# The last stage in four groups of two tiles, with one group's mixing between the feed-forward steps of another

### Which function is being tuned?

```python
x = x + _L0_xattn_ref(...); x = x + _L0_attn_ref(...); x = x + _L0_ffn_ref(...)   # each with a layer norm ahead
x = x + _L1_xattn_ref(ctx_1024, _layernorm(x), ...)
x = x + _L1_attn_ref(_layernorm(x), time_decay, time_first, time_mix, Wk, Wv, Wr, Wo)   # the last stage
x = x + _L1_ffn_ref(_layernorm(x), w1, b1, w2, b2)                                      # the last stage

def _L1_attn_ref(x, ...):                  # x: 16 sequences of 64 tokens, 128 wide
    xs = x shifted by one token, 0 ahead of the first
    xm = x * time_mix + xs * (1.0 - time_mix)
    k = jnp.exp(jnp.minimum(xm @ Wk.T, 60.0)); v = xm @ Wv.T; r = xm @ Wr.T
    # Wm[h, t, u]: 0 ahead of t, exp(time_first) at u == t, exp(-dec * (t - u - 1)) behind
    wkv = einsum('htu,buhd->bthd', Wm, k * v)
    sum_k = einsum('htu,buhd->bthd', Wm, k) + 1e-16
    return (jax.nn.sigmoid(r) * wkv / sum_k) @ Wo.T

def _L1_ffn_ref(x, w1, b1, w2, b2):        # w1: 128 x 512
    h = round_to_256ths(x @ w1 + b1)
    y = GELU, linear between 33 points a quarter apart on [-4, 4]; 0 below, h above
    return round_to_256ths(round_to_256ths(y) @ w2 + b2)
```

### Which lines change?

`rest_of_layer_1` is rewritten. The eight tiles become four groups of two, each group with SBUF buffers of its own, and the loop over rounds becomes straight code. Inside an iteration the order on every engine mixes two or three groups: VectorE, for example, does the decay scan of group n + 1 between the second layer norm and the feed-forward part of group n. The mix of a token with the one before it goes into the projection: the weights are scaled once by `mix` and by `unmix`, and each projection is two matmuls, one over the tokens and one over the shifted tokens, 256 columns wide. The sigmoid is written with Tanh, with the half put into the output weights. ScalarE exponentiates the keys ahead of their clamp, and computes keys times `first` plus the small constant. The clamps of the feed-forward part at -4 and 4 are gone, and its wide steps on GpSimd as well; each rounding to 256ths is one step that adds and subtracts a large constant. A one-element Gelu or Exp stands ahead of the steps that use that function. VectorE reads `x_tok` in place, and the classes and helpers used by the old code alone are removed.

```diff
+GROUPS = 4
+DUET = TOK_TILES // GROUPS
...
-        x = pair("x", [P, D])
-        xm1, xm = pair("xm1", [P, 2, SEQ]), pair("xm", [P, 2, SEQ])
...
+        xp, kv, past = each("xp", [P, SEQS, SEQ + 1]), each("kv", [P, 2 * SEQS, SEQ + 1]), each("past", [P, 2 * SEQS, SEQ + 1])
+        h, left, rest, g_left, g_right, val = (each(n, [P, FF_BLOCKS, WIDE]) for n in (
+            "h", "left", "rest", "g_left", "g_right", "val"))
+        h_ps = bank("h_ps", [P, 2, WIDE], 2)
...
+            def keys_gates_values(n):
+                pe.wait_ge(s.xp_done, n + 1)
+                now, before = xp[n][:, :, 1:SEQ + 1], xp[n][:, :, 0:SEQ]
+                if n > 0:
+                    pe.wait_ge(s.gated, n)
+                for i, w in ((0, 0), (1, 2)):
+                    nc.tensor.matmul(seqs(kr_ps, i), w_mix[:, w], now, start=True, stop=False)
+                    mm = nc.tensor.matmul(seqs(kr_ps, i), w_unmix[:, w], before, start=False, stop=True)
+                mm.then_inc(s.kr_done, 1)
+                if n > 0:
+                    pe.wait_ge(s.kv_done, n)
+                nc.tensor.matmul(seqs(v_ps, 0), w_mix[:, 1], now, start=True, stop=False)
+                nc.tensor.matmul(seqs(v_ps, 0), w_unmix[:, 1], before, start=False, stop=True).then_inc(s.v_done, 1)
...
+            def hide(n):
+                pe.wait_ge(s.b_norm, n + 1)
+                for t in range(DUET):
+                    tr = nc.tensor.transpose(turn2_ps[:, P * t:P * t + P], norm_b[n][:, t], ident)
+                tr.then_inc(s.turned2, 1)
+                pe.wait_ge(s.xn_copied, n + 1)
+                for m in range(FF_BLOCKS):
+                    if m % 2 == 0 and n > 0:
+                        pe.wait_ge(s.h_done, FF_BLOCKS * (n - 1) + m + 2)
+                    mm = nc.tensor.matmul(h_ps[m // 2][:, m % 2], w1[:, P * m:P * m + P], xn_t[n][:], start=True, stop=True)
+                    if m % 2 == 1:
+                        mm.then_inc(s.hidden, 1)
+            def sum_up(n):
+                if n > 0:
+                    pe.wait_ge(s.o_done, n)
+                for i in range(2):
+                    pe.wait_ge(s.val_rounded, 2 * n + i + 1)
+                    for t in range(DUET):
+                        for m in (2 * i, 2 * i + 1):
+                            mm = nc.tensor.matmul(out_rows[t], val[n][:, m, P * t:P * t + P], w2[:, m], start=(m == 0),
+                                                  stop=(m == FF_BLOCKS - 1))
+                mm.then_inc(s.final, 1)
...
+            tr.then_inc(s.raw_turned, 1)
+            pe.wait_ge(s.edges, 2 * GROUPS)
+            turn(0)
+            pe.wait_ge(s.w_mixed, 3)
+            keys_gates_values(0)
+            turn(1)
+            keys_gates_values(1)
+            turn(2)
+            project(0)
+            for n in groups:
+                hide(n)
+                if n < last:
+                    project(n + 1)
+                if n + 2 <= last:
+                    keys_gates_values(n + 2)
+                if n + 3 <= last:
+                    turn(n + 3)
+                sum_up(n)
...
+            def keys_and_gates(n):
+                act.wait_ge(s.kr_done, n + 1)
+                nc.scalar.activation(k_raw[n][:], seqs(kr_ps, 0), ACT.Exp).then_inc(s.k_exp, 1)
+                nc.scalar.activation(gate[n][:], seqs(kr_ps, 1), ACT.Tanh, scale=0.5).then_inc(s.gated, 1)
...
+            def hidden_rows(n):
+                act.wait_ge(s.turned2, n + 1)
+                nc.scalar.activation(xn_t[n][:], turn2_ps[:, 0:WIDE], ACT.Copy).then_inc(s.xn_copied, 1)
+                for m in range(FF_BLOCKS):
+                    act.wait_ge(s.hidden, 2 * n + m // 2 + 1)
+                    nc.scalar.activation(h[n][:, m], h_ps[m // 2][:, m % 2], ACT.Identity, bias=b1[:, m:m + 1]).then_inc(s.h_done, 1)
+            def curve(n, i):
+                blocks = slice(2 * i, 2 * i + 2)
+                act.wait_ge(s.left_done, 2 * n + i + 1)
+                nc.scalar.activation(g_left[n][:, blocks], left[n][:, blocks], ACT.Gelu, bias=to_left[:]).then_inc(s.gl_done, 1)
+                nc.scalar.activation(g_right[n][:, blocks], left[n][:, blocks], ACT.Gelu, bias=to_right[:]).then_inc(s.gr_done, 1)
...
+            keys_and_gates(0)
+            place(1)
+            act.wait_ge(s.constants, 5)
+            present(0)
+            keys_and_gates(1)
+            place(2)
+            for n in groups:
+                if n < last:
+                    present(n + 1)
+                nc.scalar.activation(seen[:], tiny[:], ACT.Gelu)
+                hidden_rows(n)
+                curve(n, 0)
+                curve(n, 1)
+                if n + 2 <= last:
+                    nc.scalar.activation(seen[:], tiny[:], ACT.Exp)
+                    keys_and_gates(n + 2)
+                if n + 3 <= last:
+                    place(n + 3)
...
-                    nc.gpsimd.tensor_scalar(over[j][:], hq[j][:], TO_256TH + 4.0, 0.0, ALU.subtract, ALU.max).then_inc(s.over_done, 1)
-                    nc.gpsimd.tensor_tensor(rest[j][:], low[j][:], left[j][:], ALU.subtract).then_inc(s.rest_done, 1)
...
-                    ts(xm1[j][:], xp[j][:, :, 0:SEQ], unmix[:], None, ALU.mult).then_inc(s.xm1_done, 1)
...
-                    stt(xm[j][:], xp[j][:, :, 1:SEQ + 1], mix[:], xm1[j][:], ALU.mult, ALU.add).then_inc(s.xm_done, 1)
...
-                    ts(kc[j][:], ps_b[j][:, 0:P].rearrange("p (b q) -> p b q", b=2), K_CLAMP, None, ALU.min).then_inc(s.clamped, 1)
-                    ts(sums[j][:, 2:4, :], sums[j][:, 2:4, :], K_EPS, None, ALU.add).then_inc(s.eps_done, 1)
-                    ts(hq[j][:], h[j][:], TO_256TH, TO_256TH - 4.0, ALU.add, ALU.max).then_inc(s.hq_done, 1)
-                    ts(low[j][:], hq[j][:], TO_256TH + 4.0, TO_256TH, ALU.min, ALU.subtract).then_inc(s.low_done, 1)
-                    ts(left[j][:], low[j][:], 0.125 - HALF_STEP, TO_QUARTER, ALU.subtract, ALU.add).then_inc(s.left_done, 1)
-                    ts(left[j][:], left[j][:], TO_QUARTER, None, ALU.subtract).then_inc(s.left2_done, 1)
...
+            def products(n):
+                keys = kv[n][:, SEQS:2 * SEQS, 1:SEQ + 1]
+                dve.wait_ge(s.k_exp, n + 1)
+                ts(keys, k_raw[n][:], K_CEILING, None, ALU.min).then_inc(s.k_done, 1)
+                dve.wait_ge(s.v_done, n + 1)
+                dve.wait_ge(s.k_done, n + 1)
+                tt(kv[n][:, 0:SEQS, 1:SEQ + 1], keys, seqs(v_ps, 0), ALU.mult).then_inc(s.kv_done, 1)
+            def decayed(n):
+                dve.wait_ge(s.kv_done, n + 1)
+                nc.vector.tensor_tensor_scan(flat(past[n]), flat(decay_rows), flat(kv[n]), 0.0, ALU.mult, ALU.add).then_inc(s.past_done, 1)
+                dve.wait_ge(s.past_done, n + 1)
+                dve.wait_ge(s.k_first, n + 1)
+                tt(low[n][:], k_first[n][:], past[n][:, SEQS:2 * SEQS, 0:SEQ], ALU.add).then_inc(s.low_done, 1)
+                stt(top[n][:], kv[n][:, 0:SEQS, 1:SEQ + 1], first[:], past[n][:, 0:SEQS, 0:SEQ], ALU.mult, ALU.add).then_inc(s.top_done, 1)
+                dve.wait_ge(s.low_done, n + 1)
+                nc.vector.reciprocal(low[n][:], low[n][:]).then_inc(s.inverse, 1)
+                dve.wait_ge(s.top_done, n + 1)
+                dve.wait_ge(s.gated, n + 1)
+                stt(top[n][:], gate[n][:], 1.0, top[n][:], ALU.add, ALU.mult).then_inc(s.ratio, 1)
+            def mixed(n):
+                dve.wait_ge(s.inverse, n + 1)
+                dve.wait_ge(s.ratio, n + 1)
+                tt(rwkv[n][:], top[n][:], low[n][:], ALU.mult).then_inc(s.rwkv_done, 1)
+            def residual(n):
+                dve.wait_ge(s.projected, n + 1)
+                tt(flat(x5[n]), proj_ps[:, 0:WIDE], rows_in(n).rearrange("p m q -> p (m q)"), ALU.add).then_inc(s.x5_done, 1)
+                dve.wait_ge(s.x5_done, n + 1)
+                spread_of(n, x5[n], stats_b, spread_b, s.b_stats, s.b_spread)
+            def floors(n, i):
+                blocks, k = slice(2 * i, 2 * i + 2), 2 * n + i + 1
+                dve.wait_ge(s.h_done, FF_BLOCKS * n + 2 * i + 2)
+                ts(h[n][:, blocks], h[n][:, blocks], TO_256TH, TO_256TH, ALU.add, ALU.subtract).then_inc(s.h_rounded, 1)
+                dve.wait_ge(s.h_rounded, k)
+                ts(left[n][:, blocks], h[n][:, blocks], TO_FLOOR, TO_QUARTER, ALU.subtract, ALU.add).then_inc(s.left_done, 1)
+                dve.wait_ge(s.left_done, k)
+                stt(rest[n][:, blocks], left[n][:, blocks], TO_QUARTER, h[n][:, blocks], ALU.subtract, ALU.subtract).then_inc(s.rest_done, 1)
+            def lines(n, i):
+                blocks, k = slice(2 * i, 2 * i + 2), 2 * n + i + 1
+                dve.wait_ge(s.gl_done, k)
+                dve.wait_ge(s.gr_done, k)
+                tt(g_right[n][:, blocks], g_right[n][:, blocks], g_left[n][:, blocks], ALU.subtract).then_inc(s.slope_done, 1)
+                dve.wait_ge(s.rest_done, k)
+                dve.wait_ge(s.slope_done, k)
```

(128 more changed lines are left out.)

192 lines of the change are left out of this document (51 added, 141 removed).

### What does the profiler show before the change?

The page is one execution under the profiler, slowest core; times in us unless marked ns, Lnnn a source line. Parts: engine busy times, 40 slices in busy tenths (PEclk is TensorE's granted clock), DMA queues, the critical chain, the costliest instruction groups (busy, mean ns, idle before and its releaser), DMA issues. The chain is left out here.

```text
span 1905.4 us, 37004 instructions
## 1 busy us (share of the span) xinstructions
PE 1651.6 (87%) x13484; PEld 1376.1 (72%) x13484; DVE 1304.3 (68%) x2933; ACT 964.2 (51%) x1811; POOL 636.1 (33%) x868
## 2 busy tenths in 40 slices
PE   6998999999998995499999989999999899999323
PEld 3665666666667884388888888888888788988322
DVE  7666666666654873677776676767767677775577
ACT  2555555656552343256555554555545556564322
POOL 2000000000001220455653655445644565431223
PEclk8999999999998998799999999999999999999665
DMA  5533545344310113100000000000000000000000
GB/s 147 136 87 83 123 118 121 89 111 99 82 25 1 45 52 113 58 29 18 30 15 28 18 30 30 12 30 18 29 13 29 19 29 29 1 1 1 1 6 6
DMA packets 32709, 91.17 MB, mean 48 GB/s; under 512 B 8552, under 2 KB 17424, under 8 KB 32528
## 3 DMA queue, kind: packets, MB, share of 16 engines
q1 hardware_dynamic: 32384, 88.09, 17.3%
q10 hardware_dynamic: 144, 0.61, 0.2%
HBM read 40.43 MB, written 8.91 MB: 26 GB/s over the span
## 5 line engine op out<-in xcount | busy, mean ns | idle before, releaser
L384 DVE TENSOR_TENSOR c_p_lo<-c_turn_ps,c_p_hi 128x512 fp32r<-128x512 f32 x384 | 265.3, 691 | 213.0 <-ACT c_p_hi L333 198.9
L333 ACT ACTIVATE c_p_hi<-c_turn_ps 128x512 fp32r<-128x512 f32 x384 | 229.0, 597 | 295.8 <-PE c_turn_ps L241 291.8
L1005 DVE TENSOR_REDUCE a_chunk_max<-a_side_ps 128x1 f32<-128x512 f32 (+1 forms) x416 | 260.8, 665 | 111.8 <-PE a_side_ps L756 111.6
L375 DVE TENSOR_REDUCE c_chunk_max<-c_score_ps 128x1 f32<-128x1024 f32 (+2 forms) x384 | 262.2, 729 | 32.5 <-PE c_score_ps L271 32.0
L2265 PE MATMUL c_pv_ps<-c_p_hi,c_v_lo 128*128 128x256 f32 (+2 forms) x896 | 267.5, 299 | 0.0
L351 ACT ACTIVATE c_prob<-c_score_ps,c_neg_max 128x1024 f32<-128x1024 f32 (+1 forms) x256 | 245.6, 959 | 39.9 <-DVE c_neg_max L422 39.9
L241 PE MATMUL c_turn_ps<-consts,c_prob 128*128 128x128 f32 (+1 forms) x1792 | 247.4, 277 | 12.9 <-DVE c_p_lo L384 12.7
L2266 PE MATMUL c_pv_ps<-c_p_hi,c_v_hi 128*128 128x256 f32 (+2 forms) x896 | 249.7, 279 | 0.0
L2267 PE MATMUL c_pv_ps<-c_p_lo,c_v_hi 128*128 128x256 f32 (+2 forms) x896 | 249.2, 278 | 0.0
L913 ACT ACTIVATE a_prob<-a_st_ps 128x1024 f32<-128x1024 f32 (+1 forms) x224 | 214.4, 958 | 53.5 <-PE a_st_ps L740 53.5
L271 PE MATMUL c_score_ps<-c_x_hi,c_q_hi 128*128 128x512 f32 (+1 forms) x512 | 198.5, 388 | 21.1 <-issue 17.9
(11 more groups left out here) (326 smaller groups left out, 2838.3 us busy)
## 6 DMA issues: line engine op xcount, KB each, us to landing
a_stack<-a_k_hi SPq DMA_DIRECT2D x126, 200.1 KB, 4.1
a_stack<-a_k_lo SPq DMA_DIRECT2D x63, 200.1 KB, 4.2
a_ctx<-in_ctx_dram SPq DMA_DIRECT2D x16, 768.0 KB
c_ctx<-in_ctx_dram SPq DMA_DIRECT2D x16, 768.0 KB
absorbed_queries<-b_q_out SPq DMA_DIRECT2D x16, 512.0 KB, 3.3
c_q_raw<-absorbed_queries SPq DMA_DIRECT2D x16, 512.0 KB, 3.3
w<-in_L_ffn_w_dram SPq DMA_DIRECT2D x2, 512.0 KB
fold_raw<-in_L_xattn_Wkv_dram SPq DMA_DIRECT2D x2, 512.0 KB
```

What stands on the lines that cost most here:

```text
L333: last = nc.scalar.activation(p_hi[u][:, 4 * c:4 * c + 4, P * j:P * j + P], turn_ps[c % 2][:].rearrange("p (t q) -> p t q", t=4), ACT.Copy)
L375: nc.vector.reduce_max(chunk_max[:, s % 2, c:c + 1], score_ps[:, maxima_of[c]], AX_X).then_inc(chunk_max_done, 1)
L384: last = nc.vector.tensor_tensor(p_lo[u][part], turn_ps[c % 2][:].rearrange("p (t q) -> p t q", t=4), p_hi[u][part].bitcast(F32), ALU.subt ...
L1005: nc.vector.reduce_max(out, rows, AX_X).then_inc(side_taken, 1)
```

### What were the times without the change?

| what | us |
|---|---|
| median of three runs (1903.21 to 1911.39) | 1907.59 |
| the profiled execution's own time | 1907.25 |
| its span in the profile | 1905.4 |
| last stage: set-up, 1765.0 to 1769.6 | 4.6 |
| last stage: first round, 1769.6 to 1836.7 | 67.1 |
| last stage: second round with the last store, 1836.7 to 1905.4 | 68.7 |
| VectorE busy in the whole span | 1304.3 |
| VectorE busy in the last stage's 140.4 us | 96.0 |
| TensorE / ScalarE / GpSimd busy there | 42.4 / 37.7 / 40.5 |

### What was expected?

VectorE was taken to bound the last stage: about 76 us of steps with gaps, some 16 idle and 3 for the last store give about 95 for 140.4, 45 less, so 1862 us; range 1848 to 1878, 8 times in 10.

### Faster or slower?

New time over old: 0.9723, so faster.

The kernel after the change takes 1853.61 us (median of four runs, 1853.48 to 1854.74), against 1905.4 us before (the median of four runs, of which the section on the time before has three; the fourth took 1903.01). The ratio is 0.9723, with a 95% interval of 0.9704 to 0.9742, so that some 52 us are gone. The profiled execution has a span of 1851.5 us.

What follows compares the result with a forecast made beforehand.

Steps and rivals of the forecast that it cites:

- the waits behind TensorE's queue: Last stage, each group's output: VectorE idles 1.5 us a group while the last matmuls wait behind TensorE's queued work.
- What VectorE waits for stands in the open before: Last stage before: all four tiles pass each step together, so VectorE's waits (table loads, 4.83 us of matmuls) stay uncovered.
- GpSimd's steps slow VectorE: Last stage before: while GpSimd works, a 128x512 VectorE subtraction takes 1214 ns; an undisturbed addition of that size takes 678.
- VectorE's steps add to 73 us, 76 with gaps: New last stage: VectorE's steps take 18.3 us a group, 73 for four groups, about 76 with gaps between dependent steps.
- Idle time at the ends, for want of other work: VectorE idle: about 6 us at the stage's start, 4 in the last group's hidden layer, 2 at its end.
- Engines in fixed order might not overlap, which would make 1935 us: Last stage: groups don't overlap, engine times add to 40 us a group, 160 with 8 of start; slower had chance 0.03.

### Why was the prediction right, and where its sum was off?

The forecast was 1862 us, between 1848 and 1878, from a last stage cut from 140.4 to about 95 us; 1853.61 us was measured, and 86.9 us for the stage. The direction and the main mechanism held. One step, the waits behind TensorE's queue, did not, and the gain was larger than forecast by some 8 us. The stage's 53.6 us divide as follows; the first two parts come from runs that put them back, and the third is what is left:

| part | us of the stage | shown by |
|---|---|---|
| order: one group's mixing beside another's feed-forward | 23.0 | the new steps in the old order of two rounds: 109.9 us |
| GpSimd's wide steps gone, four feed-forward steps made two | 15.6 | both put back in that old order: 125.5 us |
| the other changed steps, the start, the store between the rounds | 15.0 | what is left to the 140.5 us of before; read from the traces, not tested |

The first two lines depend on the order in which parts are put back. Put back in the new order, GpSimd's steps and the four steps cost 11.5 and 8.8 us, 20.3 together, which would leave 18.3 for the order.

The main cause is therefore double. VectorE waits less, because the order puts work between each step and the next one of its group: 19.4 us idle in place of 42.0 with the same work in the old order. And VectorE has less to do, 67.5 us busy in place of 96.0, in a stage where it sets the pace: 6.7 us of VectorE's steps added to the new kernel made the stage 8.8 us longer.

- **What VectorE waits for stands in the open before.** Right. In the old order of two rounds the new steps still leave 42.0 us of idle time. TensorE's granted clock was lower in that run, 0.65 against 0.76; what share that has in the waits, no run separates. With all four groups side by side in every step, which is the other way to have more work ready, the stage took 100.4 us, 13.5 more than with the mixed order.
- **GpSimd's steps slow VectorE.** Right. Two 512-wide GpSimd steps for each half of a group's feed-forward part, put beside VectorE with nobody waiting for them, cost 11.5 us, and VectorE's busy time rose by 11.3. The rows of before point to nearly the same: eight subtractions that take 1214 - 684 = 530 ns too long are 4.2 us, eight in-place subtractions (950 ns against 427) another 4.2, and two more groups of eight steps with constants (617 against 427) 1.5 each. Which steps are slowed depends on which fall beside GpSimd: with the steps put back, that subtraction took 732 ns, and others took the loss. The prediction lists both of GpSimd's wide steps as removed, but one of them, the subtraction `d_rest`, went to VectorE, where it takes 5.5 us; the forecast's sum of VectorE's steps had it in.
- **VectorE's steps add to 73 us, 76 with gaps.** This is the term that was mis-sized. The single steps were right: a half of a group's feed-forward part took 4.04 us for 3.95, the scan 1.24 for 1.3, the reciprocal 1.75 for 1.8, and mean duration times count, over all of VectorE's rows of the stage, adds to 73.6 us for 73. But durations must not be added as if one step began where the last one ended. Neighbouring steps overlap in the trace (the reciprocal starts at 1776.37, while the step ahead of it, begun at 1775.97, takes 0.48), and 73.6 us of durations are 67.5 us of busy time. With some 3.3 us of short gaps that is 70.8, 5 us under the forecast: the 3 us for gaps were right, but the overlaps, 6 us, were not taken off.
- **TensorE's queue delays each output, 1.5 us a group.** Wrong, in size and in kind. Only one of the three outputs between groups waited, for 1.03 us, 3.5 us less than forecast, and no queue held it: TensorE stood idle for 1.42, 1.36 and 0.45 us ahead of the last matmuls of the three outputs, waiting for VectorE. For the first two outputs these matmuls took 1.16 us, at a granted clock of 1.00 (2.4 GHz), which VectorE's other steps covered. For the third they took 2.07 us at 0.50 (1.2 GHz), and VectorE had fewer steps to put there, as there is no fifth group. TensorE was busy for 46.8 us in all, 11.7 a group, where 13 were forecast.
- **Idle time at the ends, for want of other work.** Right: 5.1 us at the start for 6, 4.2 at the last group's hidden layer for 4, 2.2 at its output for 2, 3.1 for the last store for 3.
- **Engines in fixed order might not overlap, which would make 1935 us.** Not seen. Even the new steps in the full old order took 1877.75 us.

Both misses, 5 us and 3.5 us, lie on the same side, so the forecast did not come near by errors that cancel.

Of the last 15.0 us, 10.6 are VectorE's busy time (96.0 before, 85.4 with order, GpSimd's steps and the four steps put back). The removed copy, the two mixing steps and the eps steps make up 9.8 us of that time in the trace of before. The addition of `d_over`, gone too, is another 5.0, and the `d_rest` that VectorE took over, 5.5, goes against it. No run put these back one by one, so their share is read and not tested; the same holds for ScalarE's table loads, eight before and three in that run. Of the waits in that part, VectorE's first step stood idle for 4.68 us behind the decay rows before and for 0.91 us now, and the second round's first step for 1.84 us behind the first round's store.

The Trainium skill says in "ScalarE: Activation LUTs", under "Table sets: the hidden batching unit", that Exp and Tanh lie in one table set. The trace agrees: the stage after has five table loads of 1283 ns in place of eight, all at the one-element Gelu and Exp, and none at Tanh.

### What carries over to other kernels?

Read the idle time of the engine that sets the pace by its releaser, and ask whether the long part of the releasing engine can stand beside a long part of the waiting one; here that was worth 18.3 to 23.0 us, and twice as many groups in lockstep saved only 9.4. Look for steps of one form whose mean is far above that of like steps elsewhere in the trace: beside GpSimd they cost 11.5 us here, while GpSimd's own results were not late (in the first round of before its last `d_rest` was done at 1818.77, and VectorE's first step to read `d_rest` began at 1820.44). When steps of one engine are added up, take busy time per group from a stretch where the engine never waits, and not the sum of the rows' durations, which was 6 us too long here.

### What was not expected of the hardware?

GpSimd does not slow every step of VectorE beside it. In the run with two GpSimd steps put beside each half of the feed-forward part, a step with constants went from 427 to 814 ns on average and the addition from 691 to 1046, while a product with two inputs (692 ns, as without GpSimd) and the subtraction (732 for 684) hardly changed.

TensorE ran at a higher granted clock with more to do: 0.76 over the new stage, against 0.62 over the old, with 46.8 us busy of 86.9 in place of 42.4 of 140.5. With the same matmuls it was 0.65 in the order of two rounds, 0.71 in one round, and 0.68 in the mixed order with GpSimd's steps or with two more VectorE steps beside, so it does not follow the order alone. The two levels are 1.2 and 2.4 GHz, which are 0.5 and 1.0 of full speed, so that such means lie between. In the last 19.5 us of the new stage it is 0.59, and TensorE, busy 27.2 us of the 47 before, is busy for 8.6 of them.
